# Two attentions and their maxima: rounded product triples in the first attention and the value projection, and another order of maxima, sums and exponentials

## What was changed

In the first attention, keys are projected from differences of context tiles (`dc_hi`, `dc_lo`), 512 keys at a time, so that each tile's product adds to the scores already in one double bank, which is never cleared. The exponential is taken twice for each half, once rounded and once in full; VectorE makes the low part from them, and the weighted sum is three rounded products. GpSimd's staging copies and the loops are gone. In the first maxima the values grow in the same way from context differences in three rounded products, with 26 units ahead instead of 18, eight staging slots, and two rise buffers a head. In the many heads, ScalarE keeps the third rise of a tile before the second exponential, and VectorE takes the third larger and the tail's maximum before the second sum.

```diff
-V_STAGE = 5
-V_EARLY = 18
+V_STAGE = 8
+PRING = 3
+V_EARLY = 26
 def attention_one_head(core, g):
-        s_banks = core.psum("s_banks0", [P, 2, NQ], ctx)
+        s_banks = core.psum("s_banks0", [P, NQ], ctx)
-        aux = core.psum("aux0", [P, 2, BANK], ctx)
+        aux = core.psum("aux0", [P, 2, 2, BANK], ctx)
+            def project(c):
+                for j, (w, x) in enumerate(((wk_hi, g.dc_hi), (wk_hi, g.dc_lo), (wk_lo, g.dc_hi))):
+                    last = pe.matmul(aux[:, c % 2, 0, 0:width], w[:, :], x[:, at:at + width], start=(j == 0), stop=(j == 2))
+                last.then_inc(kv_psum, 1)
+                for t in value_tiles(c):
+                    last = pe.matmul(aux[0:m, c % 2, 1, i * P:(i + 1) * P], g.ctxT[:, t * P:t * P + m], g.wvT[:, :],
+                                     start=True, stop=True)
+                last.then_inc(kv_psum, 1)
+            def scores(t, h):
+                if t > 0:
+                    pe.wait_ge(p_ready, 2 * t - 1 + h)
...
+                for k_part, q_part in ((k_hi, g.q_hi), (k_hi, g.q_lo), (k_lo, g.q_hi)):
+                    last = pe.matmul(s_banks[:, half(h)], k_part[:, c % 2, col:col + P], q_part[:, half(h)],
+                                     start=False, stop=False, skip_group_check=True)
+                last.then_inc(s_ready, 1)
+            def weighted(t):
+                pe.wait_ge(p_ready, 2 * t + 2)
...
+                parts = ((v_hi, p_hi, PRING), (v_lo, p_hi, PRING), (v_hi, p_lo, 2))
+                for j, (v_part, p_part, ring) in enumerate(parts):
+                    if j == 2:
+                        pe.wait_ge(lo_ready, 2 * t + 2)
+                    for h in range(HALVES):
+                        last = pe.matmul(o_banks[:, half(h)], v_part[0:m, c % 2, col:col + P],
+                                         p_part[0:m, t % ring, half(h)], ...)
+            for t in range(TILES + 1):
+                if t < TILES:
+                    for h in range(HALVES):
+                        scores(t + 1, h)
+                if t % 4 == 1 and t // 4 < CHUNKS:
+                    project(t // 4 + 1)
+                weighted(t)
+            def exp(t, h):
+                act.wait_ge(s_ready, 2 * t + h + 1)
+                if t >= PRING:
+                    act.wait_ge(pv_done, t - PRING + 1)
+                act.activation(p_hi[0:m, t % PRING, half(h)], s_banks[0:m, half(h)], ACT.Exp, scale=scale)
+                if t >= 2:
+                    act.wait_ge(den_done, t - 1)
+                act.activation(p_full[0:m, t % 2, half(h)], s_banks[0:m, half(h)], ACT.Exp, scale=scale).then_inc(p_ready, 1)
+            def low_probs(t):
+                for h in range(HALVES):
+                    dve.wait_ge(p_ready, 2 * t + h + 1)
+                    if t >= 2:
+                        dve.wait_ge(pv_done, t - 1)
+                    dve.tensor_tensor(p_lo[0:m, t % 2, half(h)], p_full[0:m, t % 2, half(h)],
+                                      p_hi[0:m, t % PRING, half(h)].bitcast(F32), ALU.subtract).then_inc(lo_ready, 1)
 def experts(core, g):      # GpSimd, at the end
+            pool.tensor_copy(g.wv_hi[:, :], values).then_inc(g.wk_split, 1)
+            pool.wait_ge(g.wk_split, 3)
+            pool.tensor_tensor(g.wv_lo[:, :], values, g.wv_hi[:, :].bitcast(F32), ALU.subtract).then_inc(g.wk_split, 1)
 def first_maxima(core, g, keep):
-        rise = core.sb("rise0", [P, 2, BANK], ctx=ctx)
+        rise = core.sb("rise0", [P, 2, 2, BANK], ctx=ctx)
-                pe.matmul(banks[0:keys, 6 + u % 2, :], g.ctxT[:, t * P:t * P + keys],
-                          g.w_kv[:, HEADS * DH + part * BANK:HEADS * DH + (part + 1) * BANK],
-                          start=True, stop=True).then_inc(v_full, 1)
+                for j, (x, w) in enumerate(((g.dc_hi, g.wv_hi), (g.dc_hi, g.wv_lo), (g.dc_lo, g.wv_hi))):
+                    last = pe.matmul(banks[:, 6 + part, :], x[:, t * P:(t + 1) * P], w[:, cols], start=(t == 0 and j == 0),
+                                     stop=False, skip_group_check=True)
+                last.then_inc(v_full, 1)
-                    if done[e][1]:
-                        act.wait_ge(max_dve, done[e][1])
 def many_heads(core, g):   # ScalarE, then VectorE
                         if h == 0:
                             keep_rise(p + 1, second)
-                    keep_rise(p + 1, third)
+                            keep_rise(p + 1, third)
...
                     larger(p + 1, second)
+                    larger(p + 1, third)
+                    work = side_work(p, t)
+                    if work is not None and work[0] == "tail":
+                        reduce_last(p + 1, work[2])
                     gather(p, 2 * t + 1)
...
-                    larger(p + 1, third)
```

More of the change, by code:

```diff
@@ L232, in _ @@
             dve.wait_ge(ctx_in[1], 16)
+            dve.tensor_copy(g.ctx_tail[:, :], g.ctxT[:, TILES * P:NK])
             dve.tensor_copy(g.ctx_r[:, half:NK], g.ctxT[:, half:NK]).then_inc(ctx_ready, 1)
@@ L282, in attention_one_head @@
     with ExitStack() as ctx:
[L283 to L286, removed]
+        wk_hi, wk_lo = core.sb("wk0T_hi", [P, P], F32R, ctx), core.sb("wk0T_lo", [P, P], F32R, ctx)
+        k_hi, k_lo = core.sb("k_hi0", [P, 2, BANK], F32R, ctx), core.sb("k_lo0", [P, 2, BANK], F32R, ctx)
+        v_hi, v_lo = core.sb("v_hi0", [P, 2, BANK], F32R, ctx), core.sb("v_lo0", [P, 2, BANK], F32R, ctx)
+        p_hi, p_lo = core.sb("p_hi0", [P, PRING, NQ], F32R, ctx), core.sb("p_lo0", [P, 2, NQ], F32R, ctx)
+        p_full = core.sb("p_full0", [P, 2, NQ], ctx=ctx)
         den = core.sb("den0", [P, NQ], ctx=ctx)
@@ L289, in attention_one_head @@
         bv_wide, bias = core.sb("bv_wide0", [P, P], ctx=ctx), core.sb("bias0", [P, P], ctx=ctx)
-        s_banks = core.psum("s_banks0", [P, 2, NQ], ctx)
+        s_banks = core.psum("s_banks0", [P, NQ], ctx)
         o_banks = core.psum("o_banks0", [P, NQ], ctx)
-        aux = core.psum("aux0", [P, 2, BANK], ctx)
-        staged, kv_psum = core.sem("staged0"), core.sem("kv_psum0")
-        k_hi_ready, k_lo_ready, v_ready = core.sem("k_hi_ready0"), core.sem("k_lo_ready0"), core.sem("v_ready0")
@@ L295, in attention_one_head @@
[L295 to L298, removed]
-        block = ctx.enter_context(nc.Block())
[L301 to L315, removed]
+        aux = core.psum("aux0", [P, 2, 2, BANK], ctx)
@@ new lines, in attention_one_head @@
+        names = ("w_rounded0", "w_split0", "kv_psum0", "k_hi_ready0", "k_lo_ready0", "v_hi_ready0", "v_lo_ready0", "s_ready0",
+                 "p_ready0", "lo_ready0", "pv_done0", "den_done0", "den_psum0", "bv_ready0", "bias_psum0", "o_ready0",
+                 "out_psum0", "chained_b")
+        (w_rounded, w_split, kv_psum, k_hi_ready, k_lo_ready, v_hi_ready, v_lo_ready, s_ready, p_ready, lo_ready, pv_done,
+         den_done, den_psum, bv_ready, bias_psum, o_ready, out_psum, chained) = (core.sem(n) for n in names)
@@ L317, in _, with keys_of, half, value_tiles @@
+        block = ctx.enter_context(nc.Block())
+        def keys_of(t):
+            return P if t < TILES else TAIL
+        def half(h):
+            return slice(h * BANK, (h + 1) * BANK)
+        def value_tiles(c):
+            return range(4 * c, min(4 * c + 4, TILES + 1))
         @block.tensor
         def _(pe):
[L319 to L326, removed]
-                last.then_inc(kv_psum, 1)
@@ L329, in scores @@
[L329 to L336, removed]
-                    for h in range(HALVES):
-                        last = pe.matmul(s_banks[:, i % 2, h * BANK:(h + 1) * BANK], k_part,
-                                         q_part[:, h * BANK:(h + 1) * BANK], start=(j == 0), stop=(j == 3))
-                last.then_inc(s_ready, 1)
@@ L342, in weighted @@
[L342 to L349, removed]
+            def project(c):
+                width = chunk_width(c)
+                if c >= 2:
+                    pe.wait_ge(k_lo_ready, c - 1)
+                    pe.wait_ge(v_lo_ready, c - 1)
+                at = c * BANK
+                for j, (w, x) in enumerate(((wk_hi, g.dc_hi), (wk_hi, g.dc_lo), (wk_lo, g.dc_hi))):
+                    last = pe.matmul(aux[:, c % 2, 0, 0:width], w[:, :], x[:, at:at + width], start=(j == 0), stop=(j == 2))
+                last.then_inc(kv_psum, 1)
+                for t in value_tiles(c):
+                    i, m = t % 4, keys_of(t)
+                    last = pe.matmul(aux[0:m, c % 2, 1, i * P:(i + 1) * P], g.ctxT[:, t * P:t * P + m], g.wvT[:, :],
+                                     start=True, stop=True)
+                last.then_inc(kv_psum, 1)
@@ new lines, in scores @@
+            def scores(t, h):
+                c, col = t // 4, (t % 4) * P
+                if t > 0:
+                    pe.wait_ge(p_ready, 2 * t - 1 + h)
+                if t % 4 == 0:
+                    pe.wait_ge(k_lo_ready, c + 1)
+                if t == 0:
```

(150 more changed lines are left out.)

## The computation

```python
x = x + L0_xattn(ctx, ctx, layernorm(x))   # one head of 128: softmax(q k^T / sqrt(128)) (ctx Wv^T + bv), times Wo
x = x + L0_ffn(layernorm(x))               # 8 experts, top 2
x = x + L1_xattn(layernorm(x), ctx)        # 16 heads of 64: kv = ctx @ w_kv; softmax(q k^T / 8) v, times w_out
x = x + L1_ffn(layernorm(x))
```

## Where the time went without the edit

| | |
|---|---|
| median of three runs | 2502.83 us (2500.57 to 2505.74) |
| the profiled execution, its span | 2501.78 us, 2500.0 us |
| busy: TensorE, VectorE, ScalarE, GpSimd | 2361.2, 1762.4, 1508.7, 1058.9 us |
| TensorE busy, 150 to 250 us (first attention) | 100.00 of 100 us, granted clock 1.00 |
| TensorE busy, 460 to 500 and 500 to 600 us (first maxima) | 40.00 of 40, 91.76 of 100 us, clock 1.00 and 0.88 |
| TensorE busy, 640 to 2400 us (many heads) | 1711.81 of 1760 us, clock 1.00 |
| ScalarE: exponential of 1024 columns, ReLU of 512 | 1023 ns, 597 ns |
| VectorE: sum of 1024 columns, larger of 512 with its read-out, copy of 512 | 1225 ns, 688 + 83 ns, 691 ns |
| TensorE: one rounded matmul of 512 columns (L1265, low keys) | 392 ns |

### One profiled run, no edit

One profiled execution on the slowest core, in us unless ns is written; L12 is line 12 of the kernel. 1 busy time (PEld: TensorE's weight loads), 2 busy tenths in 40 slices (PEclk: granted clock), 3 DMA queues, 4 the chain that ended last, 5 costly groups with the idle time before them and its releaser, 6 DMA issues. The chain is left out here.

```text
span 2500.0 us, 37953 instructions
## 1 busy us (share of the span) xinstructions
PE 2361.2 (94%) x12596; PEld 1238.0 (50%) x12596; DVE 1762.4 (70%) x3064; ACT 1508.7 (60%) x2061; POOL 1058.9 (42%) x925
## 2 busy tenths in 40 slices
PE   5899899998999999999999999999999999999996
PEld 3566587334444444444444444444444444444444
DVE  7533432676878887878878787877887878776663
ACT  0233333665777677677767776776677667765551
POOL 5100001002545544544554455545544545547880
PEclk8899899998999999999999999999999999999998
DMA  1000012451000000000000000000000000000002
GB/s 67 1 0 0 27 44 73 182 192 36 18 14 12 18 22 18 12 26 14 14 16 22 18 12 18 22 14 16 14 26 14 15 15 22 17 16 22 21 8 84
DMA packets 81745, 74.91 MB, mean 30 GB/s; under 512 B 4856, under 2 KB 65048, under 8 KB 81184
## 3 DMA queue, kind: packets, MB, share of 16 engines
q1 hardware_dynamic: 81568, 72.67, 8.8%
HBM read 41.71 MB, written 30.95 MB: 29 GB/s over the span
## 5 line engine op out<-in xcount | busy, mean ns | idle before, releaser
L1244 POOL TENSOR_TENSOR den<-den,p_ring 128x416 f32<-128x416 f32 (+1 forms) x800 | 972.8, 1219 | 842.8 <-ACT p_ring L1405 842.8
L1405 ACT ACTIVATE p_ring<-banks_d 128x1024 f32<-128x1024 f32 (+1 forms) x816 | 827.9, 1023 | 140.1 <-PE banks_d L1265 111.4
L1513 DVE TENSOR_TENSOR den<-den,p_ring 128x608 f32<-128x608 f32 (+1 forms) x800 | 855.1, 1074 | 40.4 <-ACT p_ring L1405 36.2
L1279 PE MATMUL banks_d<-p_ring,v 128*64 128x512 f32 (+1 forms) x3264 | 827.9, 610 | 0.0
L1489 DVE CUSTOM_DVE_ANT_0 rise<-banks_d,rise 128x512 f32<-128x512 f32 x672 | 462.6, 688 | 255.9 <-PE banks_d L1302 255.2
L1415 ACT ACTIVATE rise<-banks_d 128x512 f32<-128x512 f32 x672 | 401.5, 597 | 258.3 <-PE banks_d L1302 258.3
L1265 PE MATMUL banks_d<-q,kk 64*128 64x512 f32 x3264 | 539.2, 403 | 0.0
L1265 PEld LDWEIGHTS banks_d<-q,kk 64*128 64x128 f32 x3264 | 309.2, 185 | 91.0 <-ACT p_ring L1405 28.4
L1279 PEld LDWEIGHTS banks_d<-p_ring,v 128*64 128x64 f32 (+1 forms) x3264 | 183.1, 135 | 323.6 <-issue 239.7
L1302 PE MATMUL banks_d<-ahead,q 64*128 64x512 f32 x1344 | 307.8, 441 | 29.4 <-DVE maxbuf L1489 21.5
L1265 PE MATMUL banks_d<-q,kl 64*128 64x512 f32 x1632 | 332.8, 392 | 0.0
(11 more groups left out here) (230 smaller groups left out, 1929.2 us busy)
## 6 DMA issues: line engine op xcount, KB each, us to landing
v_scratch<-v_stage SPq DMA_DIRECT2D x100, 256.0 KB, 2.0
v<-v_scratch SPq DMA_DIRECT2D x96, 256.0 KB
o_scratch<-o_raw SPq DMA_DIRECT2D x8, 512.0 KB, 4.0
o_all<-o_scratch SPq DMA_DIRECT2D x8, 512.0 KB, 7.4
up<-in_c_fc SPq DMA_DIRECT2D x8, 256.0 KB, 2.7
down<-in_c_proj SPq DMA_DIRECT2D x8, 256.0 KB, 3.0
ctxT<-in_ctxT SPq DMA_DIRECT2D x1, 1602.0 KB, 11.3
ctxT<-in_ctxT SPq DMA_DIRECT2D x1, 1600.0 KB, 7.8
```

Source lines behind the costliest of these rows:

```text
L1244: pool.tensor_tensor(acc, acc, new, ALU.add).then_inc(den_pool, 1)
L1279: last = pe.matmul(o_banks[rows, h, :], v[0:keys, ci % VRING, t % 4, rows], p_ring[0:keys, G % RING, head * BANK:(head + 1) * BANK], start ...
L1405: act.activation(p_ring[0:keys, G % RING, :].rearrange("p (b n) -> p b n", b=2), s_banks[0:keys, 2 * h:2 * h + 2, :], ACT.Exp, scale=scale ...
L1513: dve.tensor_tensor(acc, acc, new, ALU.add).then_inc(den_vector, 1)
```

## A guess before measuring

TensorE was taken to bound all three changed places: 2503 - 41 (first attention) - 15 (first maxima) - 30 (many heads) = 2417 us, range 2390 to 2447, with 0.94 on faster by over 0.2%.

## Measured

Run time went down by 3.3%.

| | before | after |
|---|---|---|
| median | 2501.7 us (4 runs) | 2418.43 us (4 runs, 2417.02 to 2421.43) |
| ratio, 95% interval | | 0.9669, 0.965 to 0.9687 |
| span of the profiled execution | 2500.0 us | 2416.5 us |
| TensorE busy | 2361.2 us (94%) | 2304.9 us (95%) |

The changed kernel is 83 us faster. The time can be divided at rows that both traces have: the first key projection, the copy of the first attention's output, the first statistics of the layernorm ahead of the first maxima, the first key projection of the many heads, and their last spread.

What follows compares the result with a forecast made beforehand.

Steps and rivals of the forecast that it cites:

- The first attention: 41 us forecast: First attention: TensorE needs 3.2 us a tile instead of 4.0, ScalarE and VectorE hidden; 51 tiles times 0.8 give 41 us.
- The first maxima: 15 us forecast: First maxima: 0.3 us saved in 38 rounds, and four more rounds lose their values to the early part; 15 us in all.
- the extra early value units: First maxima: four more rounds lose their values to the early part, where TensorE waits for the layernorms; within the 15 us.
- The forecast's 2.3: First maxima: TensorE's round is 2.07 us, but VectorE sets it with two passes of 0.77 and a 0.69 copy, about 2.3.
- The many heads: 30 us forecast: Many heads: banks freed earlier save 0.26 us in 84 groups and 0.38 in 56, 43 us at most, counted as 30.
- 13, a guess: Many heads: sums come later and delay the next maximum, so 30 us is counted where 43 is the most.
- The risk that was named: Many heads: exponential behind the third maximum not hidden, 1.5 us in 84 groups, 126 against 86 gained, 2543 us; slower 0.04.

## Afterwards

### Why the prediction was right in its total, and where its terms missed

Forecast were 2417 us, measured 2418.4 (ratio 0.9669, 0.965 to 0.9687). The forecast rested on TensorE's time in each of three places. The main cause of the measured 83 us is that TensorE, which sets the pace, has less to do for each tile of the first attention: 42.4 of the 83 us. Next come waits of TensorE that fell away while many heads were worked, 31.9 us, and shorter rounds in the first maxima, 10.8 us. That the total came within 2 us is in part luck: the first maxima gave 4.2 us less than forecast, the first attention and the many heads 3.3 more.

**The first attention: 41 us forecast, 42.4 measured.** The forecast took TensorE's time for a tile, 4.0 us before and 3.2 after, with ScalarE and VectorE hidden. Measured are 206.7 / 51 = 4.05 and 164.3 / 51 = 3.22 us. TensorE is busy in 100 of 100 us after as before. Where it comes from was tried: one pass of two matmuls put back on each tile cost 24.4 us (2442.9 us), the full-precision weighted sum put back cost 18.2 us (2436.7 us). In the stage alone they are 24.1 and 17.2 us, together 41.3 of the 42.4; that keys are now projected 512 at a time was not tried apart. The larger part is thus not the rounding: it is that the scores grow in a bank that is never cleared, so that the shift is put in once and not on every tile. The weighted sum costs 1.71 us a tile in full precision and 1.38 as six rounded matmuls.

**The first maxima: 15 us forecast, 10.8 measured. This step failed, and in its premise.** The forecast said that the extra early value units fall where TensorE waits for the layernorms. It did not wait for them even before the change. The timeline of the kernel before shows it: the layernorms' last step starts at 441.51 and takes 1.22 us, but TensorE is busy with value products (L856) until its transposes begin at 445.19.

```profile
435.13 10.22 PE L856 MATMUL banks_m<-w_kv,ctxT 128*128 128x512 f32 x22 [0.79 <-ACT v_stage L958]
...
441.51 1.22 DVE L1028 TENSOR_TENSOR xn<-xn,beta 128x1024 f32<-128x1024 f32 x1
...
445.19 1.04 PE L108 MATMUL banks_m<-ident,xn 128*128 128x128 f32 x8
...
446.26 1.23 DVE L1031 COPY xnT<-banks_m 128x1024 f32<-128x1024 f32 x1 [3.53 <-PE banks_m L108]
```

The same rows after the change, where VectorE is idle 8.95 us:

```profile
398.42 1.23 DVE L1066 TENSOR_TENSOR xn<-xn,beta 128x1024 f32<-128x1024 f32 x1
...
407.52 1.04 PE L109 MATMUL banks_m<-ident,xn 128*128 128x128 f32 x8
408.60 1.23 DVE L1069 COPY xnT<-banks_m 128x1024 f32<-128x1024 f32 x1 [8.95 <-PE banks_m L109]
```

So the stretch up to the transposes grew from 18.6 to 23.5 us: a loss of 4.9 where none was counted. With 18 units ahead again, and the rest as changed, it is 17.0 us. The rounds behind it gave 15.7 us (from the first pass to the many heads, 134.8 to 119.1 us), as much as was forecast for the stage. A round went from 2.58 to 2.27 us. The forecast's 2.3 was luck: it let VectorE set the round and gave TensorE 2.07 us, but TensorE is busy without a gap, its six rounded products take 1.60 us and not 1.4, and VectorE is idle 0.34 us a round. The second rise buffer has no part in it that shows: with one buffer the kernel takes 2417.1 us. The eight staging slots were not tried apart. With 18 units ahead the rounds took 3.5 to 4.9 us longer, of which 2.8 by estimate belong to a lower clock at their start in the one execution that was profiled. The kernel took 2412.9 us, 5.5 less than the changed one, and the two intervals of the ratio just overlap (0.9615 to 0.9658, and 0.965 to 0.9687): that 18 units are better is likely and not shown.

**The many heads: 30 us forecast, 31.9 measured.** The forecast took two waits of TensorE for a free bank, 0.26 us in 84 groups and 0.38 in 56, 43 us together, and took off 13, a guess, for sums that come later and delay the next maximum. The 42.4 us of waits fell to 1.1, so the next maxima were hardly late; what took from the gain was another wait of TensorE, at the head of a pair, that grew by 6.8 us. Together 34.5 us of waits went, 2.6 more than the stage gained. That much is scatter: in the four other traces that leave the many heads as changed the stage took 1819.5 to 1824.0 us, against 1822.5 in the changed kernel. With only the third maximum of a group put back behind the sum and the exponential the kernel took 2440.0 us, 21.6 more, and the 84 waits returned (21.6 us). With only the tail's maximum put back behind VectorE's sum it took 2426.7 us, 8.2 more: 13.5 us of waits returned and the 6.8 at the head of a pair went. The tail's move is worth about two fifths of the 21 us that its waits suggested, for two reasons. With the third maximum early the tail's waits are only 0.24 us each and not 0.38. And moving VectorE's sum behind the tail's maximum makes the last sum of a pair start behind one of GpSimd, so that it takes 1.66 us instead of 0.78 and holds up the next pair's low keys, for which TensorE waits.

The Trainium skill, in "SBUF — State Buffer", section "Who interferes with whom", says that a VectorE instruction with two inputs in SBUF contends with a GpSimd instruction that reads SBUF, and that the order of issue decides who blocks. These traces agree at the pair's end: the sum takes 1.66 us where it starts 0.16 us behind GpSimd's sum, and 0.78 us where it starts 0.15 us ahead of it.

**The risk that was named did not come.** The exponential that now waits for the third maximum could have cost 1.5 us in 84 groups, 2543 us in all. TensorE shows no wait for it in the many heads, and putting the third maximum back behind the exponential made the kernel slower by 21.6 us, not faster.

**The rest.** The join and the last layer took 58.9 us against 57.1. The traces point to the clock: TensorE's mean granted clock over this stretch was 0.75 in the changed kernel's profiled execution and 0.82 in that of the kernel before. In the six traces of the experiments, which leave this part as changed, it was 0.82 each time, and the stretch took 56.4 to 57.7 us. So this 1.7 us is not the change.

### What to carry to other kernels

Where one engine is busy without a gap, count the instructions that it runs for each tile: a forecast from their spacing came within 2 us in the first attention, and an accumulation that never clears its bank saved more than cheaper products did. Before work is moved into a stretch "where the engine waits anyway", look at which engine ends that stretch: here VectorE's idle time ahead of the copy of the transposes (3.53 us) said already that TensorE was the late one. When two profiled executions differ by a few microseconds in a stretch, compare the granted clock there before the kernel is blamed. A wait that is removed is worth its length only if what was moved behind it meets nothing; look for the next place where the moved work collides.

### What the runs showed of the hardware that was not expected

A full-precision matmul pair of 512 columns shows less than it costs: the next matmul's start follows 1.31 us after the first, and the cost of 1.71 us appears only at the one behind it, 0.63 us on instead of 0.23.

TensorE's clock was granted at 1.00 (2.4 GHz) while the rounds carried value products and fell to 0.50 (1.2 GHz) when only the passes of 0.67 us with waits between them were left. The changed kernel, windows view, columns as above:

```profile
500.00:510.00 10.00, 9.19 (x39) 4.33 (x37) 7.53 (x19) 7.19 (x13) 0.00 (x0) 1.00 0.49 183
510.00:520.00 10.00, 8.21 (x27) 3.55 (x25) 8.42 (x26) 7.37 (x13) 0.00 (x0) 0.68 0.00 1
520.00:530.00 10.00, 8.49 (x27) 4.09 (x25) 8.92 (x22) 3.58 (x6) 0.00 (x0) 0.50 0.01 2
```

Value units moved away from the rounds lengthen this slow end. Read in stretches of 1 us, the clock was at 0.50 from about 514 to 547 us in the changed kernel and from about 520 to 547 with 18 units ahead; in the kernel before it was from about 573 to 596. How many microseconds of that end the clock alone costs was not tried.
